# Two normalisations moved from ScalarE to VectorE, a new timetable, and dense products at listed places of TensorE's queue

## The chip, the cores and the metric

One Trainium2 chip, eight cores, one program. Each core computes four of the 32 images and the cores exchange nothing. The metric is the device time of the slowest core in microseconds, taken as a median over runs. PE is TensorE, DVE is VectorE, ACT is ScalarE, POOL is GpSimd and SP is SyncE, whose queue starts nearly all transfers.

## What is computed

Each image is 56 by 56 pixels of 64 channels. It goes through windowed attention with an MLP, then through a linear attention, then through a mixture of eight experts. Cut to what matters:

```python
# x: (32, 56, 56, 64)
y = ln(x); win = roll_and_cut_into_7x7_windows(y)
q, k, v = split_heads(win @ qkv_w.T + qkv_b)                  # 8 heads of 8 channels
p = softmax(q @ k.T / sqrt(8) + rel_bias + mask)
x1 = x + unwindow((p @ v) @ proj_w.T + proj_b)
h = ln(gelu(ln(x1) @ fc1_w.T + fc1_b))                        # 256 hidden
t = x1 + h @ fc2_w.T + fc2_b
u = ln(t)                                                     # linear attention over the image
kv = sum_over_pixels(norm4(k(u)) outer norm4(v(u))) / 3136    # needs the whole image
t = t + u + gelu((q(u) @ kv + u) @ W_proj.T + b)
xn = ln(ln(t)); w, idx = top2(softmax(xn @ Wr + br))          # eight experts
out = t + ... + sum(w_e * (gelu(xn_e @ W1_e + b1_e) @ W2_e + b2_e))
```

`ln` is (x - mean) / sqrt(variance + eps). The change touches the first two of them: `ln(x)` and `ln(x1)`.

## The kernel before, in words

A core's four images are cut into 32 groups `g` of four tiles; a tile is a pair of windows, 98 tokens of 64 channels. Eight groups make an image. A group passes a front (everything up to the sum G for the linear attention, steps from `st1` to `Gs`) and a back (from `lp` to `fin`: output projection, router, 16 half experts `in0` to `in15` with their gelus `h0` to `h15`, four products `out0` to `out3`, the sum `comb`). The back of an image can start only when the fronts of all its eight groups are through (`mixp0` to `mixp3` on PE, `mixd0` to `mixd3` on DVE). So the program has three stages: the first image's fronts alone, then fronts of one image beside backs of the one before, and at the end backs alone.

The order of the work is written out by hand. `FRONT` and `BACK` list, engine by engine, the steps that it does for each group, and `TIMETABLE` gives each step and group an integer. `ORDER` sorts each engine's steps by these integers, and every engine works through its list in order. A step waits for its inputs on semaphores (`now`); a step that isn't ready holds up all behind it on its engine. The same integers decide which of the eight PSUM banks a product gets (`bank_of`, `freed_by`); `take` makes PE wait until the earlier reader of that bank is done. The integers are no times of the chip, and only their order is used.

The first normalisation of a group: DVE takes mean and variance (`st1`, `mv1`, L1214 and L1221), POOL makes the reciprocal deviation `rs` (`r1`, `pw1`, L1505 and L1511) and the product mean times `rs` (`mm1`, L1517), ACT turns its sign and adds one (`n1`, L1650) and then computes `z` tile by tile (step `z`, L1656, four instructions). The second is alike: `st2`, `mv2`, `r2`, `pw2`, `m2` (L1522), `n2` (L1667), and `z2` (L1672, four instructions on ACT). After each, ACT writes the high half (`zh`, `z2h`, L1645), POOL (`zl`, L1527) or DVE (`z2l`, L1292) the low half in float16, and PE transposes both at once (`zT`, `z2T`, L863). The normalisations of u and of the last stage have always run on DVE, with the same instruction that the change uses (L1227, L1383).

Before the first groups some setup steps run once: `w1hi` on ACT (L1681, L1684) and `w1lo` on POOL (L1500) split the experts' weights, `hot` on PE and `pos1` on DVE (L1193) lay out the position bias, and `bi` on POOL (L1490, eight steps of four instructions) adds the mask to it for each of the first eight groups. `stay_awake` (L875) puts 32 dense products, whose results are overwritten, ahead of the query product of group 1.

Of the kernel before, what the change touches and what calls it, by code (L numbers as in the profile page):

```python
# [39 lines left out]
WAKE, WAKE_PRODUCTS = 1, 32  # L40
AWAKE, AWAKE_PRODUCTS = range(2, 11), 0


def constants():
# [15 lines left out]
    for k, v in parts.items():  # L60
# [10 lines left out]
    dve="""pos1 wcen eb st1 mv1 keA ve sb0 sb1 sb2 sb3 mx0 mx1 mx2 mx3 rc on x1 st2 mv2 z2l st30 st31 mv3 t stu mvu u ul kvss kvr  # L71
           kvn Gs mixd0 mixd1 mixd2 mixd3""",
    act="""w1hi n1 z zh zt qs kt exp pt0 pt1 pt2 pt3 os ot n2 z2 z2h z2t ge0 ge1 hnt0 hnt1 uh uts sq sl sd""",
    pool="""w1lo bi r1 pw1 mm1 zl keB sub0 sub1 sub2 sub3 r2 pw2 m2 x1b r3 pw3 ru pwu tu kse""",
# [34 lines left out]
    hot: 2054  # L109
    eoff: 2906  # L110
    csum: 3944
    zT: 4003 4570 5166 5975 9540 10572 12409 13833 15285 18151 19036 20506 22447 23692 25822 32625 34487 37114 40321
        43123 44753 45704 49360 53128 55801 58664 60745 62955 66454 68517 73536 74316
    q: 4142 4892 5381 6936 9759 10973 12548 14996 15904 18457 19412 20970 22588 25670 31735 34422 35829 38784 41199
        43949 47860 49264 52024 54576 57591 60344 62973 65583 68025 71464 74670 75265
    k: 4172 4862 5410 6189 9788 11157 12577 14937 16110 18333 19358 21032 22826 24064 25965 33544 35439 37929 41022
        43262 45639 48637 50737 54199 56415 59504 61981 64656 66828 70628 74071 75764
    v: 4201 4787 5305 6114 9818 11031 12607 13992 16316 18363 19451 21074 22751 25700 31907 34824 36312 39203 42465
        44944 48240 49379 52891 55005 57620 60521 63003 65613 68702 72302 74842 75794
    s0: 4622 5084 6824 7474 10030 11516 12878 15337 16452 18640 19635 22088 23495 29494 32166 34723 36387 39586 42364  # L120
        44465 48472 49919 52232 55496 58262 60663 63318 65688 68602 72656 74936 76610
    s1: 4704 5830 7061 8053 10336 11599 13738 15526 17256 19199 20525 22364 25284 29985 33104 35076 37563 40511 42540
        45557 48555 50643 53200 55719 58439 62187 64471 65837 69537 73016 75450 76897
    pT0: 6549 7696 8659 10711 11755 14589 16158 17420 18866 20745 22889 24891 29691 32946 34517 36850 40145 42639
        45823 48790 51002 52478 56051 57897 61223 63127 66260 69184 72809 75107 76979 78879
    pT1: 6595 7742 8878 10772 11796 14753 16198 17506 18929 20786 22999 24932 29732 32987 34606 36896 40186 42680
        45874 48830 51076 52519 56114 57938 61264 63168 66301 69274 72858 75148 77020 78920
    pT2: 6679 7826 8917 10828 11849 14792 16237 17544 18997 20824 23038 24971 29771 33026 34645 36974 40224 42718
        45921 48871 51152 52558 56152 57976 61302 63206 66340 69312 72896 75186 77059 78958
    pT3: 6723 7870 8956 10867 11895 14831 16276 17638 19057 20875 23105 25016 29810 33064 34683 37021 40281 42771  # L130
# [382 lines left out]
def build(nc, x, cst, wts, brow, w1, w2, amask, rel, out):  # L513
# [7 lines left out]
    with ExitStack() as ctx:  # L521
# [1376 lines left out]
```

## Time and profile before

| | |
|---|---|
| median of 3 runs | 1054.2 us (1051.9 to 1055.1) |
| the profiled execution, its own time | 1057.3 us |
| its span, slowest core (core 3) | 1055.5 us |
| spans of the other cores | 1043.8 to 1052.0 us |
| busy share of the span | PE 87%, ACT 78%, DVE 75%, POOL 62% |
| granted TensorE clock, mean of core 3 | 0.927 of full |
| steps' edges on core 3 | first `zT` at 41 us, last step of the image sums at 276, 489, 710 and 929 us |

A busy PE isn't a PE at its peak: its matmuls are pipelined, and each counts with its latency. The span is cut below at the edges named in the last line: setup to 41 us, first image's fronts to 276, fronts beside backs to 929, backs alone to the end.

### The profile page before, as it was taken

The page shows a single profiled execution, that of the slowest core. Times are in us where ns is not written, and L with a number is a line of the kernel's source. Part 1 is how long each engine was busy: PE and PEld are TensorE (multiplying, and loading weights), DVE is VectorE, ACT ScalarE, POOL GpSimd, SP SyncE. Part 2 cuts the span into 40 slices and gives each one's busy share as a digit, 9 for nine tenths or more (in the row PEclk, how much of TensorE's full clock was granted, in tenths as well). Part 3 has the DMA queues.
Part 4 walks back from the last instruction along what each step waited for, and adds up shares of the span by engine and source line. Part 5 has one row for each costly group of instructions (what it writes and reads, how often), then busy time and mean ns, then how long its engine had stood idle before and what let it go on. Part 6 is the DMA issues. An engine that isn't in the chain of part 4 may idle for free. (4 is left out here: it accounts for less than half of the span.)

```text
span 1055.5 us, 30170 instructions; the slowest of 8 cores (1043.8 to 1055.5 us)
## 1 busy us (share of the span) xinstructions
PE 919.9 (87%) x9876; PEld 609.4 (58%) x9876; DVE 787.8 (75%) x3119; ACT 820.8 (78%) x1775; POOL 657.6 (62%) x1134
## 2 busy tenths in 40 slices
PE   4667987687789999999988999898999999999997
PEld 2446776575655666566655566565556665544543
DVE  4467578889887778888878887788878886775742
ACT  0537578688777989898889989888988898967764
POOL 2598756567476656766766766666765765556532
PEclk9678569889698999999999999999999999989999
DMA  7000000000002201111011111101210112112222
GB/s 170 23 2 9 5 10 6 5 9 7 5 3 71 60 22 40 41 41 41 10 37 36 44 37 44 38 10 40 68 40 11 37 32 67 40 36 71 72 70 74
DMA packets 31078, 39.11 MB, mean 37 GB/s; under 512 B 7364, under 2 KB 30404, under 8 KB 30660
## 3 DMA queue, kind: packets, MB, share of 16 engines
q1 hardware_dynamic: 30924, 37.19, 13.1%
q8 instruction: 81, 1.33, 0.5%
q14 instruction: 73, 0.60, 0.2%
HBM read 33.49 MB, written 3.69 MB: 35 GB/s over the span
## 5 line engine op out<-in xcount | busy, mean ns | idle before, releaser
L1805 ACT ACTIVATE ht<-ps,packed 128x392 f32<-128x392 f32 x512 | 269.2, 594 | 48.3 <-PE ps L1078 41.6
L1088 PE MATMUL ps<-ht,we 128*64 128x392 f32 x1024 | 193.4, 503 | 1.2 <-ACT ht L1805 0.6
L1078 PE MATMUL ps<-xs,we_hi 128*128 128x392 f16 x512 | 172.8, 337 | 12.0 <-ACT ht L1805 3.3
L1078 PE MATMUL ps<-xs,we_lo 128*128 128x392 f16 x512 | 171.7, 335 | 0.0
L1540 POOL TENSOR_TENSOR sc<-sc,mx 113x392 f32<-113x392 f32 x128 | 108.0, 858 | 44.6 <-DVE mx L1260 44.4
L1439 DVE SCALAR_TENSOR_TENSOR yg<-ps,packed,gb 128x392 f32<-128x392 f32 x128 | 77.1, 617 | 51.1 <-DMA gb<-gates 28.3
L1088 PEld LDWEIGHTS ps<-ht,we 128*64 128x64 f32 x1024 | 64.6, 136 | 76.3 <-issue 61.0
L1633 ACT ACT_TABLE_LOAD x70 | 89.8, 1283 | 23.2 <-DVE packed L1186 20.3
L1511 POOL TENSOR_TENSOR rs<-ve,cs 98x4 f32<-98x4 f32 x96 | 98.5, 1026 | 11.3 <-POOL ve L1505 0.4
L1078 PEld LDWEIGHTS ps<-xs,we_hi 128*128 128x128 f16 x512 | 51.4, 100 | 75.9 <-issue 24.2
L927 PE MATMUL ps<-cs,pr 113*98 113x113 f32 x512 | 73.9, 301 | 9.8 <-DVE sc L1255 5.8
L1639 ACT ACTIVATE pt<-ps 98x392 f32<-98x392 f32 x128 | 59.5, 501 | 22.1 <-PE ps L927 21.8
L1255 DVE TENSOR_TENSOR sc<-ps,bias 113x392 f32<-113x392 f32 x128 | 67.1, 554 | 10.5 <-PE ps L916 5.2
L927 PEld LDWEIGHTS ps<-cs,pr 113*98 113x98 f32 x512 | 61.0, 149 | 18.8 <-DVE sc L1255 7.5
L1505 POOL TENSOR_TENSOR ve<-mv,cs 98x4 f32<-98x4 f32 x96 | 22.4, 234 | 77.6 <-DVE mv L1221 77.1
L916 PE MATMUL ps<-kexp,qs 32*64 32x196 f32 x1024 | 63.3, 368 | 7.5 <-DVE kexp L1238 1.5
L1260 DVE TENSOR_REDUCE mx<-sc 113x8 f32<-113x392 f32 x128 | 67.9, 550 | 0.7
L1078 PEld LDWEIGHTS ps<-xs,we_lo 128*128 128x128 f16 x512 | 50.8, 99 | 19.8 <-issue 1.9
L1299 DVE BATCH_NORM_STATS2 st<-hid 98x6 f32<-98x256 f32 x128 | 46.1, 412 | 16.9 <-ACT hid L1738 16.6
L996 PE MATMUL ps<-packed,hnt 128*98 128x64 f32 x512 | 53.8, 262 | 1.6 <-ACT hnt L1639 1.3
L996 PEld LDWEIGHTS ps<-packed,hnt 128*98 128x98 f32 x512 | 51.1, 178 | 6.3 <-issue 3.3
L1602 POOL TENSOR_TENSOR yg<-yg 128x392 f32<-128x392 f32 x32 | 33.0, 1030 | 33.0 <-DVE yg L1439 33.0
(209 smaller groups left out, 2285.3 us busy)
## 6 DMA issues: line engine op xcount, KB each, us to landing
gb<-gates SPq DMA_DIRECT2D x128, 196.0 KB, 3.8
xg<-in_x SPq DMA_DIRECT2D x32, 98.0 KB
out_y<-yo SPq DMA_DIRECT2D x32, 98.0 KB
bias<-in_rel SPq DMA_DIRECT2D x1, 1200.5 KB, 12.0
bias<-in_w SPq DMA_DIRECT2D x2, 512.0 KB
packed<-in_wts SPq DMA_DIRECT2D x1, 871.5 KB, 8.4
gb<-in_amask SPq DMA_DIRECT2D x2, 300.1 KB
we<-in_w SPq DMA_DIRECT2D x1, 512.0 KB
```

The costliest lines, as they stand in the source:

```text
L916: last = pe.matmul(bank(f"s{pair}{half}", g)[C * w:C * (w + 1), 4 * WA * t2:4 * WA * (t2 + 1)], qs[chans, WA * t:WA * t + C], kexp[chans, ...
L927: last = pe.transpose(bank(f"pT{t}", g)[0:TOK, 128 * hp:128 * hp + ROWS], pr[0:ROWS, 2 * pair + half, 4 * WA * t2 + TOK * hp2:4 * WA * t2 ...
L996: last = pe.matmul(bank("fc2", g)[0:TOK, C * t:C * (t + 1)], hnt[:, t, h, :], wf2[:, h, :], start=(h == 0), stop=(h == 1))
L1078: last = pe.matmul(bank(f"in{b}", g)[:, 0:GTOK], we1[half][:, 128 * b:128 * (b + 1)], xs[:, g.j % 2, :], start=(half == 0), stop=(half == 1))
L1088: last = pe.matmul(bank(f"out{p}", g)[C * e:C * (e + 1), 0:GTOK], we2[:, b, :], ht[:, b % 8, :], start=(h == 0), stop=(h == 1), skip_group ...
L1255: dve.tensor_tensor(sc[0:ROWS, i, :], bank(f"s{i // 2}{i % 2}", g)[0:ROWS, 0:HEADS * WA], bias[0:ROWS, 4 * (g.j % GROUPS) + i, :], ALU.add ...
L1260: dve.tensor_reduce(mx[0:ROWS, i, :], sc[0:ROWS, i, :].rearrange("p (h k) -> p h k", k=WA), AX, ALU.max)\
L1439: dve.scalar_tensor_tensor(out=yg[:, p, :], in0=bank(f"out{p}", g)[:, 0:GTOK], scalar=be2[:, p:p + 1], in1=gb[:, p, :], op0=ALU.add, op1=A ...
L1511: pool.tensor_tensor(rs[L][:, g.j % 2, :], ve[L][:, g.j % 2, :], k("minushalf")[0:TOK], ALU.pow)\
L1540: pool.tensor_tensor(s, s, mx[0:ROWS, i, :].unsqueeze(2).to_broadcast([ROWS, HEADS, WA]), ALU.subtract)\
L1633: act.add_instruction(mybir.InstLoadActFuncSet(act_func_set_id=TABLES[functions], name=f"I-{nc.next_id()}", engine=mybir.EngineType.Activa ...
L1805: act.activation(ht[:, b % 8, :], bank(f"in{b}", g)[:, 0:GTOK], ACT.Gelu, bias=be1[:, b:b + 1], scale=1.0 / WSCALE).then_inc(S["h_ready"], 1)
```

## The change

The integers of `TIMETABLE` are all new. Steps `z` and `z2` are DVE's now; `n1`, `n2` and `m2` are gone; `mm1` has two instructions where it had one, because the subtraction on DVE wants mean minus one deviation. The dense products stand where the table `AWAKE` lists them (41 places, 201 products), inside `take`, so ahead of the waits of the step that they belong to: 173 of them in the fronts of groups 0 to 11, 11 at `xnT` and `logit` of group 24, and 17 ahead of the last `comb`. The 32 of before are gone.

```diff
-WAKE, WAKE_PRODUCTS = 1, 32
-AWAKE, AWAKE_PRODUCTS = range(2, 11), 0
...
-    zT: 4003 4570 5166 5975 9540 10572 12409 13833 15285 18151 19036 20506 22447 23692 25822 32625 34487 37114 40321
...
+AWAKE = """
+    G: 3x4
+    comb: 31x17
...
+    onT: 0x6 1x12 2x6 3x7
...
+    zT: 2x10 3x10
+"""
...
+            dense = ident.bitcast(BF16)
+            for _ in range(PRODUCTS.get((use, g.n), 0)):
+                eng.matmul(bank(use, g)[:, 0:256], dense[:, 0:128], dense, start=True, stop=True)
...
+            def ln1n(g):
+                now(dve, "zlo_ready", g, -1)
+                now(dve, "mean_1", g)
+                for t in range(GT):
+                    last = dve.tensor_scalar(z[:, t, :], xg[:, g.j % XBUF, C * t:C * (t + 1)], less[:, g.j % 2, 1, t:t + 1],
+                                             rs["1"][:, g.j % 2, t:t + 1], ALU.subtract, ALU.mult)
+                last.then_inc(S["z_ready"], 1)
...
+            def z2n(g):
+                now(dve, "z2lo_ready", g, -1)
+                normalize(g, "2", z2, lambda t: x1[:, t, :], "z2_ready")
...
-                pool.tensor_tensor(less[:, g.j % 2, 0, :], mv["1"][:, g.j % 2, :, 0], rs["1"][:, g.j % 2, :], ALU.mult).then_inc(S["mean_1"], 1)
...
+                pool.tensor_tensor(less[:, g.j % 2, 0, :], ve["1"][:, g.j % 2, :], rs["1"][:, g.j % 2, :], ALU.mult).then_inc(S["mean_1"], 1)
+                now(pool, "mean_1", g, 0, 0)
+                pool.tensor_tensor(less[:, g.j % 2, 1, :], mv["1"][:, g.j % 2, :, 0], less[:, g.j % 2, 0, :], ALU.subtract)\
+                    .then_inc(S["mean_1"], 1)
...
-            def normalize1(g):
-                now(act, "zlo_ready", g, -1)
-                now(act, "shift_1", g)
```

Three places show how the order moves. The first is POOL right after setup. In a row, before (`ve`, `rs`, `less` are `r1`, `pw1`, `mm1`; `we_lo` is `w1lo`; `zhl` is `zl`):

```order
L1505 TENSOR_TENSOR ve<-mv,cs 98x4
L1500 TENSOR_TENSOR we_lo<-bias,we_hi 128x2048
L1511 TENSOR_TENSOR rs<-ve,cs 98x4
L1517 TENSOR_TENSOR less<-mv,rs 98x4
L1527 TENSOR_TENSOR zhl<-z,zhl 98x4x64
```

And after, from the second group's `less` on:

```order
L1540 TENSOR_TENSOR less<-mv,less 98x4
L1546 TENSOR_TENSOR zhl<-z,zhl 98x4x64
L1525 TENSOR_TENSOR ve<-mv,cs 98x4
L1531 TENSOR_TENSOR rs<-ve,cs 98x4
L1538 TENSOR_TENSOR less<-ve,rs 98x4
L1540 TENSOR_TENSOR less<-mv,less 98x4
L1525 TENSOR_TENSOR ve<-mv,cs 98x4
L1531 TENSOR_TENSOR rs<-ve,cs 98x4
L1538 TENSOR_TENSOR less<-ve,rs 98x4
L1540 TENSOR_TENSOR less<-mv,less 98x4
L1520 TENSOR_TENSOR we_lo<-bias,we_hi 128x2048
L1546 TENSOR_TENSOR zhl<-z,zhl 98x4x64
```

The first group's `zl` stands ahead of `w1lo` now, where it stood behind it. A little further on, POOL's first two `bi` steps stand in one run of eight instructions, where `zl` of group 2 stood between them.

The second place is DVE, from the once-only steps to the first score work (`ht` is `pos1`, `we` is part of `eb`, `kexp` is `keA`, `vexp` is `ve`, `sc` is `sb`). Before:

```order
L1206 TENSOR_SCALAR we<-we 128x1024
L1208 TENSOR_SCALAR brb<-brb 98x8
L1209 TENSOR_TENSOR packed<-ps,packed 128x16
L1200 SCALAR_TENSOR_TENSOR packed<-ps,packed 128x64 x2
L1238 TENSOR_TENSOR kexp<-kt,cs 128x392
L1246 TENSOR_TENSOR vexp<-ps,cs 98x64x8
L1238 TENSOR_TENSOR kexp<-kt,cs 128x392
L1255 TENSOR_TENSOR sc<-ps,bias 113x392 x2
```

After:

```order
L1222 BN_STATS st<-xg 98x6 x4
L1229 BN_AGGR mv<-st 98x2 x4
L1201 COPY ht<-ps 8x490 x4
L1201 COPY ht<-ps 8x441
L1214 TENSOR_SCALAR we<-we 128x1024
L1216 TENSOR_SCALAR brb<-brb 98x8
L1217 TENSOR_TENSOR packed<-ps,packed 128x16
L1208 SCALAR_TENSOR_TENSOR packed<-ps,packed 128x64 x2
L1254 TENSOR_TENSOR kexp<-kt,cs 128x392
L1262 TENSOR_TENSOR vexp<-ps,cs 98x64x8
L1247 TENSOR_SCALAR z<-xg,less,rs 98x64 x4
L1254 TENSOR_TENSOR kexp<-kt,cs 128x392
```

`pos1` stands behind the statistics of group 3 (it stood behind those of group 2), and the `z` of group 2 stands between `ve` and the second `keA`.

The third place is PE at the same time (`zT` is L863 and then L883, q and k L881 and then L895, v L902 and then L914, scores L916 and then L928, the dense products L875 and then L741). Before:

```order
L902 MATMUL ps<-wa_split,zt 98x64 x16
L881 MATMUL ps<-zt,wa_split 64x196 x4
L875 MATMUL ps<-cs 128x256 x32
L881 MATMUL ps<-zt,wa_split 64x196 x4
L916 MATMUL ps<-kexp,qs 64x196 x8
L863 MATMUL ps<-ident,zhl 128x98 x4
```

After:

```order
L914 MATMUL ps<-wa_split,zt 98x64 x16
L895 MATMUL ps<-zt,wa_split 64x196 x8
L741 MATMUL ps<-cs 128x256 x11
L928 MATMUL ps<-kexp,qs 64x196 x8
L741 MATMUL ps<-cs 128x256 x10
L883 MATMUL ps<-ident,zhl 128x98 x4
L741 MATMUL ps<-cs 128x256 x3
L914 MATMUL ps<-wa_split,zt 98x64 x16
```

The dense products stand in small lots ahead of steps that wait for a copy or a softmax part, and no longer in one lot ahead of a product that others wait for.

## Rows read from the trace of the kernel before

**Rows 1.** Busy time by stretch, core 3: PE, PEld, DVE, ACT, POOL, granted clock.

```profile
150.00:200.00 50.00, 38.56 (x504) 32.28 (x504) 43.55 (x160) 36.75 (x78) 28.74 (x46) 0.84 0.03 8
...
41.00:276.00 235.00, 180.90 (x2376) 146.19 (x2373) 172.53 (x593) 159.68 (x355) 159.97 (x233) 0.78 0.02 7
276.00:929.00 653.00, 600.03 (x6638) 392.01 (x6634) 525.20 (x2144) 571.11 (x1227) 421.70 (x754) 0.97 0.13 37
...
929.00:1055.00 126.00, 118.03 (x784) 58.13 (x783) 69.28 (x296) 81.56 (x177) 61.26 (x123) 0.97 0.24 67
```

**Rows 2.** PE alone, one stretch at each clock: busy time, granted clock.

```profile
139.00:156.00 17.00, 15.12 (x112) 0.51 0.01 3
...
166.00:180.00 14.00, 11.63 (x192) 0.98 0.03 8
```

**Rows 3.** One line's instructions: ns shortest/median/longest (fc1, 256 columns).

```profile
L976 PE MATMUL ps<-wf_split,z2t x256: 270/273/448, 92.7 to 897.9; 128*98 128x256 f16 x128
```

**Rows 4.** Groups of instructions, whole span: busy us, mean ns, idle before.

```profile
L1672 ACT ACTIVATE z<-x,shift,rs 98x64 f32<-98x64 f32 x128 | 46.1, 435 | 2.1 <-ACT shift L1667 0.4
...
L1656 ACT ACTIVATE z<-xg,less,rs 98x64 f32<-98x64 f32 x128 | 46.0, 438 | 1.0 <-ACT less L1650 0.4
...
L1227 DVE TENSOR_SCALAR u<-tt,mvu,rsu 98x64 f32<-98x64 f32 x128 | 40.7, 380 | 0.5 <-POOL rsu L1511 0.4
...
L1667 ACT ACTIVATE shift<-shift 98x4 f32<-98x4 f32 x32 | 6.8, 212 | 0.0
...
L1650 ACT ACTIVATE less<-less 98x4 f32<-98x4 f32 x32 | 6.4, 204 | 0.0
```

**Rows 5.** Busy by stage of single lines: L1656, then L1672 (ACT), then L1227 (DVE).

```profile
41.00:276.00 235.00, 18.64 (x52) 0.78 0.02 7
276.00:929.00 653.00, 25.92 (x72) 0.97 0.13 37
...
41.00:276.00 235.00, 14.37 (x40) 0.78 0.02 7
276.00:929.00 653.00, 31.71 (x88) 0.97 0.13 37
...
41.00:276.00 235.00, 10.39 (x36) 0.78 0.02 7
276.00:929.00 653.00, 30.33 (x92) 0.97 0.13 37
```

**Rows 6.** One line's instructions: ns shortest/median/longest (DVE's u normalisation).

```profile
L1227 DVE TENSOR_SCALAR u<-tt,mvu,rsu x128: 279/305/1317, 127.6 to 910.7; 98x64 f32<-98x64 f32 x128
```

**Rows 7.** Timeline of the program's start: start us, us, instruction, idle before.

```profile
31.05 2.89 DVE L1193 COPY ht<-ps 8x490 f32<-8x490 f32 x5
...
34.52 3.81 POOL L1500 TENSOR_TENSOR we_lo<-bias,we_hi 128x2048 f16<-128x2048 f32 x1
...
40.76 0.51 PE L863 MATMUL ps<-ident,zhl 98*128 98x98 f16 x4 [6.69 <-POOL zhl L1527]
...
47.06 3.65 POOL L1490 TENSOR_TENSOR bias<-ht,gb 113x392 f32<-113x392 f32 x4
```

**Rows 8.** Timeline near 64 us: a DVE instruction beside POOL's bias tiles.

```profile
63.77 6.27 DVE L1238 TENSOR_TENSOR kexp<-kt,cs 128x392 f32<-128x392 f32 x1 [7.18 <-ACT kt L1639]
...
65.98 3.64 POOL L1490 TENSOR_TENSOR bias<-ht,gb 113x392 f32<-113x392 f32 x4
```

**Rows 9.** Timeline: the 32 dense products of before.

```profile
51.63 3.67 PE L875 MATMUL ps<-cs 128*128 128x256 bf16 x32
```

**Rows 10.** Who PE waited for, 276 to 929 us: total us, times, longest.

```profile
PE ps L863 <- DVE z2hl L1292: 7.9, 12, 1.3
...
PE ps L1078 <- ACT ht L1805: 3.3, 6, 1.5
```

**Rows 11.** Timeline of ACT around a table load.

```profile
538.36 1.28 ACT L1633 ACT_TABLE_LOAD   x1
539.65 0.31 ACT L1760 ACTIVATE kvlog<-kvss 98x128 f32<-98x128 f32 x1
```

More of the change, by code:

```diff
@@ L70 @@
     pe="""hot csum eoff zT q k v s0 s1 pT0 pT1 pT2 pT3 o0 o1 o2 o3 oT onT proj z2T fc10 fc11 hT0 hT1 fc2 uT kv G mixp0 mixp1 mixp2 mixp3""",
[L71 to L74, printed above, removed]
+    dve="""pos1 wcen eb st1 mv1 z keA ve sb0 sb1 sb2 sb3 mx0 mx1 mx2 mx3 rc on x1 st2 mv2 z2 z2l st30 st31 mv3 t stu mvu u ul kvss kvr kvn Gs
+           mixd0 mixd1 mixd2 mixd3""",
+    act="""w1hi zh zt qs kt exp pt0 pt1 pt2 pt3 os ot z2h z2t ge0 ge1 hnt0 hnt1 uh uts sq sl sd""",
+    pool="""w1lo bi r1 pw1 mm1 zl keB sub0 sub1 sub2 sub3 r2 pw2 x1b r3 pw3 ru pwu tu kse""",
     sp="""pos ld""",
@@ new lines @@
+    sto: 31005 32292 34626 36808 40431 42957 45099 48327 51286 55242 58088 60893 63518 65921 68880 72218 74585 76225
+        78363 82416 84199 86463 87426 90317 91333 92093 93809 94745 96056 97330 98600 99650
+"""
+AWAKE = """
+    G: 3x4
+    comb: 31x17
+    fc10: 4x3 8x2
+    fc2: 0x4 1x6 4x2 8x4
+    hT0: 0x7 1x2 2x5 5x6
+    hT1: 8x2
+    k: 0x6 6x2 9x2
+    kv: 6x4
+    logit: 24x4
+    oT: 4x1 7x4
+    onT: 0x6 1x12 2x6 3x7
+    pT0: 0x2 1x3
+    proj: 1x2 3x4
+    s00: 1x11 5x11 10x2 11x3
+    s10: 8x4
+    v: 2x3
+    xnT: 24x7
+    z2T: 1x1 6x2 7x6 8x2
+    zT: 2x10 3x10
@@ L488 @@
+"""
+PRODUCTS = {}
+for _entry in AWAKE.strip().split("\n"):
+    _use, _, _counts = _entry.partition(":")
+    for _count in _counts.split():
+        _n, _products = _count.split("x")
+        PRODUCTS[_use.strip(), int(_n)] = int(_products)
 DUE = {}
@@ L567, in build @@
         less = sb("less", [TOK, 2, 2, GT])
-        shift = {L: sb(f"shift{L}", [TOK, 2, 2, GT]) for L in "2ux"}
         z = sb("z", [TOK, GT, C])
@@ L869, in ln1n @@
                 split_transposes(bank("zT", g), zhl, "zT_psum")
-            def stay_awake(use, g):
-                dense = ident.bitcast(BF16)
-                for _ in range(AWAKE_PRODUCTS if g.n in AWAKE else WAKE_PRODUCTS if g.n == WAKE and use == "q" else 0):
-                    pe.matmul(bank(use, g)[:, 0:256], dense[:, 0:128], dense, start=True, stop=True)
             def channels(dst, first, signal):
@@ L971, in fc1 @@
                 now(pe, "z2T_ready", g)
-                if half == 0:
-                    stay_awake("fc10", g)
                 for t in (2 * half, 2 * half + 1):
@@ L1007, in kv @@
                 now(pe, "uT_ready", g)
-                stay_awake("kv", g)
                 for t in range(GT):
@@ L1502, in rstd @@
             def rstd(g, L):
-                now(pool, f"rstd_{L}", g, -2)
+                now(pool, "mean_1" if L == "1" else f"rstd_{L}", g, -2)
                 now(pool, f"meanvar_{L}", g)
@@ L1608, in gather @@
                     pool.tensor_tensor(y[:, 0, :], y[:, 0, :], y[:, 2, :], ALU.add).then_inc(S["y_sum"], 1)
-            steps = dict(m2=lambda g: mean_by_scale(g, "2", rs["2"][:, g.j % 2, :], "rstd_2"), mm1=mean_scaled, zl=split_low, bi=bias_tiles, w1lo=experts_low, keB=expand_keys, x1b=add_bias, tu=ut_, kse=deviation_eps, ohp=pick_parts, gate=gates)
+            steps = dict(mm1=mean_less, zl=split_low, bi=bias_tiles, w1lo=experts_low, keB=expand_keys, x1b=add_bias, tu=ut_, kse=deviation_eps, ohp=pick_parts, gate=gates)
             for L in "123ux":
```

789 lines of the change are left out of this document (377 added, 412 removed).

## The prediction

> **What bounds the kernel now.** I read the busy time by stretch first [rows 1]. From 41 to 276 us, the first image's fronts alone, nobody is full: PE is busy 77%, DVE 73%, ACT 68%, POOL 68%, and the granted clock is 0.78. From 276 to 929 us PE is busy 92%, ACT 87% (571.1 of 653), DVE 80%, and the clock is 0.97. From 929 us on PE is busy 94% with nothing else near it. So the last stage is PE's, the middle one is shared by PE and ACT, and the first is held by chains from engine to engine and by the clock. The clock at 0.78 means that TensorE ran at 1.2 GHz for twice 0.22 of the 235 us, or 103 us, and at 2.4 GHz for the rest.
>
> What 1.2 GHz costs there is seen in two stretches [rows 2]: PE is busy 15.12 of 17 us (89%) at the low level and 11.63 of 14 (83%) at the high one. An fc1 product takes 273 ns by the median and 448 at most [rows 3], 1.64 times as long. The rate of work is so 0.89 / 1.64 = 0.54 at the low level against 0.83 at the high one, and each microsecond of low clock that becomes high saves 1 - 0.54 / 0.83 = 0.35 us. All 103 us would be worth 36 us.
>
> **The normalisations.** ACT loses 256 large instructions, 46.0 and 46.1 us, and 64 small ones, 6.4 and 6.8 us [rows 4], 105 us in all of its 821. DVE gets 256 instructions of the form that it has at L1227: 40.7 us per 128 [rows 4], 81 us on top of 788. POOL gets one more small instruction in `mm1` and loses the one of `m2`, nothing on balance. By stage [rows 5]: 52 + 40 = 92 of them stand from 41 to 276 us. At the 0.289 us each of L1227 in that stage (10.39 for 36) DVE gets 26.6 us and stands at 199 of 235, 85%; ACT falls by 33.0 us and some 5 us of small ones, to 52%. From 276 to 929 us it is 72 + 88 = 160, at 0.330 us each (30.33 for 92) 53 us, and DVE stands at 578 of 653, 88.5%; ACT falls by 57.6 and some 8 us to 505, 77%. The highest DVE share that the trace shows over 50 us is 43.55, 87% [rows 1]. So the middle stage gives up one near bound and gets another of the same height, while PE at 92% stays. The latency of one chain changes little: `z2` loses one POOL step and one ACT step of 0.2 us each, and 4 instructions of 435 ns become 4 of 380.
>
> What PE waited for in the middle stage bears this out [rows 10]: the largest item is DVE's low half of z2, 7.9 us in 12 waits, which has `z2` ahead of it, and one for ACT's gelus, 3.3 us in 6. PE was idle 53 us there in all. The upper end of what a freer ACT can give is those 53 us, the lower end is below nothing, because DVE is loaded. I take 3 us, near nothing, because the waits for DVE were the larger ones and DVE is what gets the load.
>
> **The start.** Before, the first transposes of PE started at 40.76 us after 6.69 us of waiting for POOL's `zl`, and POOL was in `w1lo`, 3.81 us from 34.52 us, and then in two steps of the next groups [rows 7]. Now `zl` of group 0 stands ahead of `w1lo`, and its `z` doesn't stand behind ACT's `w1hi`. PE can start `zT` when its own setup products end, at 40.76 - 6.69 = 34.1 us. That is 6.7 us earlier. But `pos1` on DVE, at 31.05 us before, now waits for one more load and its statistics, about 3 us, and POOL's bias tiles need what it writes. They started at 47.06 us, since `zl` of group 1 stood ahead of them, and have room: with the chain 3 us later than it could have been, they still can start some 3 to 4 us earlier than they did. Everything of a group behind the scores needs them. So the start lies between 3 us lost, if the tiles follow `pos1` at once, and 6.7 us gained; I take 4, since in [rows 7] the tiles came 13 us after `pos1` and not right behind it.
>
> **The dense products.** 32 took 3.67 us [rows 9], 0.115 us each. The 173 of them in the first stage are 20 us of PE time. PE was idle 235 - 181 = 54 us there, so they fill 0.37 of its waits, if they fall into waits. I let the low clock shrink by the same share: 0.37 x 103 x 0.35 = 13 us; with DVE at 85% and rising, 12. The bounds: nothing, or with all products at the wrong place a loss of 20 us; and 36 us if the low clock goes altogether. I stay near the lower third because PE isn't what most of the stage waits for. The 32 of before stood ahead of a query product that others waited for and are gone, 3.67 us at most, which I leave in the 12. The 11 at group 24 and the 17 ahead of the last `comb` are 3 us at places where PE waits for DVE or POOL; nothing.
>
> **Whether DVE leaves room for this.** With 16 us less the first stage is 219 us long, and DVE has 199 us to do in it. Some 5.7 us of its old busy time is one `keA` that took 6.27 us beside POOL's bias tiles [rows 8] where its like take under 0.6; without that it is 193, 88%. It is the same share as in the middle stage and one above the 87% of the busiest 50 us. This is why I take no more than 16 us.
>
> **Table loads.** The new order needs 68 of them instead of 70. Each is 1.28 us, and the next instruction starts 0.01 us behind it [rows 11], so that is 2.6 us of ACT, off the path, and nothing in the sum. The Trainium skill (ScalarE: Activation LUTs, section "What ACT_TABLE_LOAD costs") puts a switch of tables at about 2.66 us, because a drain follows the load. By that page it would be 5.3 us of ACT. The trace shows no such drain behind the load at 538.36 us.
>
> **The sum.** 12 + 4 + 3 = 19 us off the profiled execution's 1057.3 us gives 1038.3. That execution lies 3.1 us above the median of its three runs, 1054.2, so I forecast 1035 us, and 1024 to 1047 for this case: the lower end with 24 us of the clock's 36, the upper with the clock or the start giving nothing.
>
> **Rivals.**
>
> *DVE becomes the bound, and the kernel is slower.* In the middle stage DVE was busy 80%, and the trace never shows it above 87% for 50 us. If the order and the waits around it don't let it rise above 84%, the 578 us of its work take 688 us instead of 653: 35 us lost, 16 to 19 won, and the time is 1071 us. The point from which it decides is 578 / (653 + 16) = 86.4%: below that share the kernel gets slower. For it: the trace shows what a DVE instruction of this kind suffers. L1227 takes 305 ns by the median and up to 1317 [rows 6], and the `keA` of [rows 8] was held 6.27 us on DVE while POOL had two bias steps and a `keB`; a `z` now stands at just such a place, beside eight bias instructions in one run. Against it: the later stages have no bias tiles, and the mean of 380 ns that I used holds these delays already. The Trainium skill (GPSIMD Engine Reference, sections "1. Specifications" and "8. Key points") says that POOL shares its SBUF interfaces with VectorE and contends with VectorE's instructions in a two-port mode or with two SBUF inputs; it speaks against bringing the normalisations to DVE. By that rule the eight bias steps of 3.65 us could each hold one `z` for their whole length, 29 us on DVE in the first stage, and the 16 us won there would be lost again. Chance of this rival 0.20.
>
> *The freer ACT is worth far more.* ACT was at 87% in the middle stage with a steady row of gelus, and PE idle 53 us. If half of that goes, 26 us, the time is 1054 - 16 - 26 = 1012 us. For it: ACT loses 66 us there, the largest single change of load in the kernel. Against it: [rows 10], where PE waits for DVE more than for ACT. Chance 0.15.
>
> *It doesn't do what it says.* The waits on the chip aren't where the list foresees them, the dense products fall partly on PE's path, the granted clock stays near 0.78 in the first stage, and the start's gain is lost at the bias tiles. Then the 12 and the 4 are gone, and it is 1051 to 1055 us. For it: PE's queue is in order, and a product laid into a wait that has ended costs 0.115 us each, or twice that at the low clock. Against it: PE was idle 54 us in that stage, more than twice what the products need. Chance 0.15.
>
> **How the numbers follow.** The forecast has 0.50, the rivals 0.20, 0.15 and 0.15. The range should leave out no more than 2 in 10. From 1014 to 1063 it holds the forecast, the third rival, half of the second and a third of the first: 0.50 + 0.15 + 0.08 + 0.07 = 0.80. A measurement of this kernel can tell about 0.3% from no change, 3 us. Faster by more than that, below 1051.0 us: the forecast's 0.50 but for 0.02, the second rival's 0.15 and 0.05 of the third, 0.68. Within it: 0.02 and 0.10 of the third, 0.12. Slower: 0.20.
>
> **What would show it.** In the changed kernel's profile: the first `zT` on PE near 34 us instead of 40.8; the last step of the first image's sums near 260 us instead of 276, with a granted clock of about 0.86 between; DVE at 85 to 88% and ACT near 77% from there on, in a middle stage of about 650 us; `z` and `z2` at 300 ns median and 330 to 380 mean; a last stage of 126 us as before. Wrong would be the forecast if the clock of the first stage stays at 0.78, if the first stage isn't shorter although the clock rose (then DVE holds it), or if the middle stage is more than 10 us away from 653 either way.

## The result and the profile after

The changed kernel takes 1048.7 us (median of 8 runs, 1046.3 to 1052.7) against 1052.6 us for the kernel before on the same chip (median of 7). An execution in which the cores of one die fall to a lower clock is some per cent longer, and such executions enter no time or ratio here. The ratio is 0.9957, with a 95% interval of 0.9936 to 0.9977: faster by 0.43%, 4.5 us. The direction held, and so did the outer range of 1014 to 1063 us. The range of the forecast's own case, 1024 to 1047 us, was missed, and so was the size: 19 us were forecast.

The profiled execution took 1046.25 us, 11 us less than the 1057.3 us of the one before. That is not the gain: single executions of one kernel differ by several us (1046.3 to 1052.7 for the changed one), and each is timed by its slowest core. This is why the stages below are medians of the eight cores. Spans and granted clocks of the changed kernel, its slowest and its fastest core:

```profile
core 7: 1044.5 us, clock 0.959
...
core 2: 1036.5 us, clock 0.958
```

Before, the cores had clocks of 0.927 to 0.939. The first section of the page gives busy time, share of the span and instructions:

```profile
PE 925.9 (89%) x10045; PEld 605.4 (58%) x10045; DVE 861.5 (82%) x3375; ACT 728.9 (70%) x1453; POOL 659.4 (63%) x1134
```

DVE went from 788 to 861.5 us of busy time and ACT from 821 to 729. So the load did move. Busy time by stretch, core 7 of the changed kernel, the stretches cut at its own edges (columns as in [rows 1]):

```profile
41.00:266.00 225.00, 182.07 (x2518) 143.86 (x2510) 199.64 (x690) 124.86 (x240) 156.38 (x229) 0.88 0.02 7
266.00:916.00 650.00, 596.20 (x6582) 384.90 (x6580) 568.14 (x2291) 512.14 (x1021) 421.62 (x747) 0.98 0.14 37
916.00:1044.00 128.00, 122.31 (x830) 60.55 (x827) 68.04 (x299) 82.35 (x178) 61.54 (x126) 1.00 0.25 67
```

Against [rows 1] the clock of the first stage is 0.88 instead of 0.78. The stage ends at 266 us instead of 276, but [rows 1] are of the slowest core of before. Core 7 of before ended its first stage at 268 us, and the same stretch reads there:

```profile
40.00:268.00 228.00, 177.52 (x2374) 143.51 (x2372) 173.00 (x594) 158.93 (x355) 160.62 (x233) 0.79 0.02 7
268.00:928.00 660.00, 604.96 (x6642) 395.27 (x6642) 528.16 (x2146) 571.52 (x1228) 421.56 (x754) 0.97 0.14 36
```

DVE's share of the first stage rose from 76% to 89% (199.64 of 225), and ACT's fell from 70% to 55%. In the middle stage DVE has 87% and ACT 79%. The table is worked out from the traces, in us. Each edge is the median of the eight cores: the start of the first `zT` on PE, and the end of the first image's last step `mixd3` on DVE. The next columns are the differences to the same edge of the second, third and fourth image, and from there to the end of the last `comb` on PE. "Low clock" is the time at 1.2 GHz between the first `zT` and the end of the first image. Three kernels were profiled twice and have two rows, which agree within 2 us in each stage. The rows below the third kernel are the experiments of the next section.

```
                          first zT  image 1 ends   +2     +3     +4   last  low clock
before                      39.7      269.4      213.1  224.0  217.9  123.0    97
before, again               39.5      268.0      213.2  224.8  217.6  121.2    89
after                       34.2      265.5      210.9  230.7  209.5  121.4    56
after, again                33.1      266.4      211.6  232.0  209.6  121.7    60
after, no dense             33.7      276.5      210.6  228.7  211.4  122.9   119
after, no dense, again      33.5      274.7      210.9  228.4  210.2  122.2   111
before, start               34.0      265.4      213.8  223.2  218.6  120.3    84
before, dense               40.0      265.8      213.9  223.4  216.9  119.9    55
before, start and dense     33.2      261.0      213.8  224.2  218.3  119.9    56
before, moved to DVE        41.6      286.8      225.4  225.3  221.8  122.1   107
after, moved back to ACT    34.7      274.0      224.5  242.9  217.2  121.2    73
after, a quarter            33.7      260.6      206.3  225.8  204.3  121.2    57
before, a quarter           40.0      260.0      206.4  213.4  214.5  120.6    66
after, twice                33.6      289.6      224.6  244.5  215.6  121.2    89
```

The first stage ends 4 us earlier (2 in the second profiles) where 16 were forecast. The middle stage became 4 us shorter (2 in the second profiles) where 3 were forecast, in three uneven parts: the second image -2, the third +7, the fourth -8. The last stage moved by less than the profiles of one kernel differ. So nearly all that is missing is missing in the first stage, although `zT` starts 5.5 to 6.4 us earlier and 30 to 40 us of low clock are gone there.

What PE waited for in the first stage shifted from ACT to DVE. The largest items from 41 to 266 us, core 7 of the changed kernel (us in total, times, longest):

```profile
PE ps L928 <- DVE kexp L1254: 6.6, 6, 1.7
PE ps L883 <- DVE z2hl L1312: 5.1, 5, 1.7
PE ps L994 <- ACT hid L1729: 2.5, 5, 1.1
```

The same view of core 7 before, whose largest item is ACT's and whose waits for DVE's `keA` (`kexp`) are few:

```profile
PE ps L948 <- ACT os L1639: 5.7, 6, 2.6
...
PE ps L916 <- DVE kexp L1238: 2.1, 2, 1.5
```

And what DVE waited for in that stretch, first before, then after:

```profile
DVE kexp L1238 <- ACT kt L1639: 20.2, 6, 7.2
```

```profile
DVE kexp L1254 <- ACT kt L1658: 2.0, 1, 2.0
```

Before, DVE stood idle ahead of `keA` for ACT's copy of the keys, 20.2 us in 6 waits. Now it is DVE that is late at `keA`: PE waits for it 6.6 us in 6 waits. The sums of such items on PE, from 41 to 265 us on core 7: before, 20.1 us for DVE and 23.1 for ACT; after, 24.8 for DVE and 13.5 for ACT. The fall for ACT is there on every core looked at, the rise for DVE is not: core 2 had 27.2 us for DVE before and 24.9 after.

The chain of work says it more plainly. From the end of the first image it can be followed back, at each step to what released it, as far as the semaphores tell. From 41 us on (medians of the eight cores, worked out from the traces) it runs before through PE for 96 us, DVE 36, ACT 39 and POOL 23. In the changed kernel it runs through DVE for 105 us, PE 37, ACT 10 and POOL 0. The second profiles give 41 and 102 us for DVE.

What a normalisation costs on DVE stands in the groups of the changed kernel (L1247 is `z`, the first row of L1235 is `z2`, the second `u`; columns as in [rows 4]):

```profile
L1247 DVE TENSOR_SCALAR z<-xg,less,rs 98x64 f32<-98x64 f32 x128 | 50.7, 458 | 3.0 <-POOL less L1540 2.5 <-POOL zhl L1546 0.5
L1235 DVE TENSOR_SCALAR z<-x,mv,rs 98x64 f32<-98x64 f32 x128 | 47.3, 432 | 1.7 <-POOL rs L1531 1.5 <-issue 0.2
...
L1235 DVE TENSOR_SCALAR u<-tt,mvu,rsu 98x64 f32<-98x64 f32 x128 | 41.9, 389 | 0.6 <-POOL rsu L1531 0.3
```

The means of 458 and 432 ns are close to those that ACT had for the same work, 438 and 435 [rows 4]. Together they are 98 us of DVE, not 81. By stage, DVE's time on L1247 alone:

```profile
33.00:265.00 232.00, 21.93 (x48) 0.88 0.03 8
265.00:920.00 655.00, 26.76 (x72) 0.98 0.14 37
```

That is 457 ns each in the first stage, where the forecast used 289, and 372 ns in the middle, where it used 330. With `z2`, which the same count puts at 17.0 us for 40, the moved work is 39 us of DVE in the first stage, not 26.6. Most of the difference is in the timeline of DVE and POOL there (start us, us, instruction):

```profile
21.90 0.98 DVE L1247 TENSOR_SCALAR z<-xg,less,rs 98x64 f32<-98x64 f32 x4 [2.05 <-POOL less L1540]
...
40.22 7.68 POOL L1510 TENSOR_TENSOR bias<-ht,gb 113x392 f32<-113x392 f32 x8 [0.20 <-DMA ht<-by_head]
...
40.96 3.05 DVE L1247 TENSOR_SCALAR z<-xg,less,rs 98x64 f32<-98x64 f32 x4
...
50.78 3.52 DVE L1247 TENSOR_SCALAR z<-xg,less,rs 98x64 f32<-98x64 f32 x4
...
52.40 3.65 POOL L1510 TENSOR_TENSOR bias<-ht,gb 113x392 f32<-113x392 f32 x4
```

Four `z` take 0.98 us alone, and 3.05 and 3.52 us with POOL's bias tiles beside them for all or part of the time. By their own durations, which overlap a little, the 8 `z` of the first stage that meet a bias tile have a mean of 1.29 us and the 40 others one of 0.36. That is 7.4 us, of the 8 by which `z` exceeds 48 times 289 ns. Net of what others gained (the `keA` of [rows 8] is 2.57 us at most on this core now), DVE's busy time in the first stage grew by about 27 to 33 us on core 7.

### The profile page after: what moved, and what is told of

Its sections match the earlier page's. It is cut to its first block, busy times and chain, and to the rows that moved or that the text cites. A ratio compares the mean times of both kernels' runs of the same rounds, so it can differ in the third digit from the quotient of the medians.

```text
span 1044.5 us, 30312 instructions; the slowest of 8 cores (1036.5 to 1044.5 us)
## 1 busy us (share of the span) xinstructions
PE 925.9 (89%) x10045; PEld 605.4 (58%) x10045; DVE 861.5 (82%) x3375; ACT 728.9 (70%) x1453; POOL 659.4 (63%) x1134
## 4 chain that ended last, share of the span: by engine, by line
PE 39%; DVE 26%; issue 9%; ACT 7%; DMA 7%; POOL 2%; SPq 1%; DVEq 0%; POOLq 0%; ACTq 0%
PE ps L1096 11%; PE ps L1086 9%; DMA gb<-gates 4%; PE ps L1005 3%; PE ps L928 2%; DVE z L1235 2%; DVE sc L1271 2%; DVE u L1235 2%; ACT ht L1796 2%; DVE z L1247 2%; PE ps L939 2%; DVE mx L1276 2%; DVE xn L1403 2%; DVE st L1319 2%; ACT L1652 2%
## 5 line engine op out<-in xcount | busy, mean ns | idle before, releaser
L1096 PE MATMUL ps<-ht,we 128*64 128x392 f32 x1024 | 196.6, 506 | 4.6 <-ACT ht L1796 3.5
L1086 PE MATMUL ps<-xs,we_hi 128*128 128x392 f16 x512 | 169.6, 331 | 10.8 <-ACT ht L1796 4.8
L1086 PE MATMUL ps<-xs,we_lo 128*128 128x392 f16 x512 | 168.3, 329 | 0.0
L1559 POOL TENSOR_TENSOR sc<-sc,mx 113x392 f32<-113x392 f32 x128 | 108.6, 864 | 50.5 <-DVE mx L1276 49.8
L1652 ACT ACT_TABLE_LOAD x68 | 87.2, 1283 | 24.2 <-DVE packed L1194 18.9
L1086 PEld LDWEIGHTS ps<-xs,we_hi 128*128 128x128 f16 x512 | 50.5, 99 | 73.3 <-ACT ht L1796 20.3
L928 PE MATMUL ps<-kexp,qs 32*64 32x196 f32 x1024 | 64.9, 376 | 12.5 <-DVE kexp L1254 6.6
L939 PE MATMUL ps<-cs,pr 113*98 113x113 f32 x512 | 66.8, 275 | 9.8 <-ACT pt L1658 2.8
L1658 ACT ACTIVATE pt<-ps 98x392 f32<-98x392 f32 x128 | 57.0, 497 | 11.0 <-PE ps L939 10.3
L939 PEld LDWEIGHTS ps<-cs,pr 113*98 113x98 f32 x512 | 52.8, 135 | 19.3 <-ACT pt L1658 4.2
L928 PEld LDWEIGHTS ps<-kexp,qs 32*64 32x64 f32 x1024 | 38.4, 147 | 27.9 <-issue 17.7
```

Of the source, the lines that this page charges most:

```text
L928: last = pe.matmul(bank(f"s{pair}{half}", g)[C * w:C * (w + 1), 4 * WA * t2:4 * WA * (t2 + 1)], qs[chans, WA * t:WA * t + C], kexp[chans, ...
L939: last = pe.transpose(bank(f"pT{t}", g)[0:TOK, 128 * hp:128 * hp + ROWS], pr[0:ROWS, 2 * pair + half, 4 * WA * t2 + TOK * hp2:4 * WA * t2 ...
L1086: last = pe.matmul(bank(f"in{b}", g)[:, 0:GTOK], we1[half][:, 128 * b:128 * (b + 1)], xs[:, g.j % 2, :], start=(half == 0), stop=(half == 1))
L1096: last = pe.matmul(bank(f"out{p}", g)[C * e:C * (e + 1), 0:GTOK], we2[:, b, :], ht[:, b % 8, :], start=(h == 0), stop=(h == 1), skip_group ...
L1559: pool.tensor_tensor(s, s, mx[0:ROWS, i, :].unsqueeze(2).to_broadcast([ROWS, HEADS, WA]), ALU.subtract)\
L1652: act.add_instruction(mybir.InstLoadActFuncSet(act_func_set_id=TABLES[functions], name=f"I-{nc.next_id()}", engine=mybir.EngineType.Activa ...
```

## The experiments

Two explanations stood against each other. By the first, the dense products and their clock bring what was forecast, and DVE's new load takes it back. By the second, the low clock costs much less than was thought, and the products bring little. In the cuts of code below, long lines are cut at their right end, and "..." stands for lines left out.

**Without the dense products.** Order and assignment of the changed kernel, no dense product at all.

```diff
-            for _ in range(PRODUCTS.get((use, g.n), 0)):
+            for _ in range(0):
```

> The changed kernel with all 201 dense products left out, everything else as it is. It asks what the dense products give. The clock is expected to fall back: low clock between the first zT and the end of the first image's sums from 56 us (median of the cores) to about 95. Theory A (the prediction's price, 0.35 us for each us of low clock): the first stage ends 14 us later, at 279, and the kernel takes about 1062 us. Theory B (VectorE holds the first stage, so the clock is worth little): the first stage ends 0 to 5 us later, and the kernel takes 1049 to 1053 us.

Measured: 1056.8 us, ratio to before 1.0035 (1.0015 to 1.0055). Against the changed kernel's 0.9957 the products are worth 0.78%, 8.2 us. That lies between what the two theories had. The first stage ends 11.0 us later (8.3 in the second profiles of both) with 63 and 51 us more of low clock, where 39 were expected. That is 0.17 us of time for one us of low clock. The stretch on core 6:

```profile
33.00:276.00 243.00, 178.88 (x2316) 145.94 (x2315) 209.93 (x679) 123.63 (x237) 163.34 (x234) 0.75 0.03 7
```

The clock falls to 0.75, lower than before's 0.79. So the new order without its products is slower than the old kernel, which has its 32: its first stage ends 7 us later in spite of a start 6 us earlier. The products bring 8 to 11 us, close to the 12 of the forecast, but they start from a worse place.

**The start alone.** Before, with four integers changed, so that the first group's `n1`, `z`, `zh` and `zl` come ahead of the once-only steps on ACT and POOL.

```diff
-    n1: 3367 3378 4192
+    n1: 2310 3378 4192
...
-    z: 3394 4267 4850
+    z: 2320 4267 4850
...
-    zh: 3472 4345 4934
+    zh: 2330 4345 4934
...
-    zl: 3905 4489 5055
+    zl: 2910 4489 5055
```

> The kernel before with four integers changed: n1, z and zh of group 0 ahead of w1hi on ScalarE, zl of group 0 ahead of w1lo on GpSimd. It asks what the earlier start alone is worth. Theory C (a start is a shift, and all behind it moves with it): first zT near 34 us instead of 39.7, first exp 3 to 6 us earlier, the first stage ends 3 to 6 us earlier than 269.4, the kernel near 1049 us. Theory D (the first stage is held by engines' loads and the order, and swallows it): first exp earlier by up to 6, the first stage ends within 2 us of 269.4, the kernel 1052 to 1055 us.

Measured: 1052.4 us, ratio 0.9989 (0.9975 to 1.0004). `zT` starts at 34.0 us and the first stage ends at 265.4, 4.0 us earlier than in the first profile of before and 2.6 earlier than in the second; the forecast had 4. The whole time shows 1.1 us, and its interval takes in no change at all.

**The dense products alone.** Before, with the changed kernel's table of products in place of the 32.

```diff
-AWAKE, AWAKE_PRODUCTS = range(2, 11), 0
+AWAKE = """
+    G: 3x4
+    comb: 31x17
...
+    zT: 2x10 3x10
+"""
...
+            for _ in range(PRODUCTS.get((use, g.n), 0)):
+                eng.matmul(bank(use, g)[:, 0:256], dense[:, 0:128], dense, start=True, stop=True)
...
-                stay_awake("q", g)
```

> The kernel before with the 201 dense products of the table AWAKE at the same steps and groups instead of its 32, all else as before. The changed kernel without them ended its first stage 11 us later with 63 us more of low clock, 0.17 us for each. If that price holds and the products find waits in this order too: low clock of the first stage from 97 to some 55 us, the stage ends 7 us earlier, the kernel near 1046 us. If they were only right for the waits of the new timetable: low clock stays above 80 us, and the kernel is at 1052 us or slower.

Measured: 1050.9 us, ratio 0.9971 (0.9941 to 1.0002), an interval that just takes in no change. 42 us of low clock are gone (97 to 55), as much as the forecast wanted, and the first stage ends 3.6 us earlier, half of the 7 expected: 0.09 us each (0.06 against the second profile of before).

**Start and products.** Both edits together, nothing moved.

> The two before it together. If start and dense products add up: the first stage ends near 257 to 260 us, and the kernel takes 1040 to 1043 us, faster than the changed kernel (1048.7), with no work moved to VectorE. If the first stage swallows the start: as with the dense products alone, 1046 us.

Measured: 1046.8 us, ratio 0.9943 (0.9925 to 0.9961). The time is the one expected if the first stage swallows the start. But the first stage doesn't: it ends at 261.0 us, 8.4 us earlier, about the sum of the two parts (4.0 and 3.6). Against the start alone it is 4.4 us for 28 us of low clock, 0.16 each. Two stretches of its core 0:

```profile
33.00:262.00 229.00, 181.38 (x2533) 145.04 (x2534) 173.61 (x618) 159.59 (x357) 166.01 (x239) 0.87 0.03 8
262.00:918.00 656.00, 603.11 (x6612) 395.59 (x6611) 522.62 (x2135) 569.23 (x1224) 420.95 (x749) 0.96 0.13 37
```

This is the closest comparison with the changed kernel: the same early start within 1 us, the same table of products, the same 56 us of low clock. What differs is the move and its order. The first stage ends 4.5 us earlier here (5.4 against the second profile), with DVE at 76%, and the chain back from its end runs through DVE for 39 us, PE 72, ACT 38 and POOL 38, where the changed kernel's has 105 of DVE. The middle stage is 5 us longer here (656.3 against 651.1 and 653.2). So the move with its order loses some 5 us in the first stage and wins 3 to 5 in the middle. This kernel has the whole gain of the change, without a normalisation moved. The intervals of the two overlap, so neither is shown to be the better one; its time is the lowest of the kernels that do the whole work.

**The move alone.** The order of before for all other steps, `z` and `z2` taken from ACT to DVE, in the places where ACT had them by the timetable.

```diff
+            def ln1n(g):
+                now(dve, "zlo_ready", g, -1)
+                now(dve, "mean_1", g)
+                for t in range(GT):
+                    last = dve.tensor_scalar(z[:, t, :], xg[:, g.j % XBUF, C * t:C * (t + 1)], less[:, g.j % 2, 1, t:t + 1],
...
+            def z2n(g):
+                now(dve, "z2lo_ready", g, -1)
+                normalize(g, "2", z2, lambda t: x1[:, t, :], "z2_ready")
...
-            def mean_scaled(g):
...
+            def mean_less(g):
```

> The kernel before with only the move: z and z2 on VectorE at the integers that they had on ScalarE, mm1 with two instructions, the small steps gone; its own timetable and its 32 dense products. It asks what the move alone does. Theory B: the first image's fronts end 5 to 10 us later than 269.4 (median of the cores), and the kernel is slower than before, about 1065 us. Theory A: the first stage within 3 us of before, and the middle stage a little shorter, 1050 to 1055 us.

Measured: 1093.8 us, ratio 1.0378 (1.0347 to 1.0409), 40 us slower, where the dearer theory had 11: 17.4 in the first stage, 17.5 in the middle. Busy time of core 4:

```profile
42.00:287.00 245.00, 185.31 (x2389) 147.91 (x2388) 208.76 (x692) 128.18 (x243) 160.42 (x234) 0.77 0.02 6
287.00:960.00 673.00, 606.34 (x6582) 397.87 (x6582) 569.92 (x2275) 512.81 (x1017) 421.62 (x745) 0.95 0.13 36
```

DVE has the same work there as in the changed kernel (208.76 against 206.6 us from 33 to 265), at 85% of a longer stage.

**The move undone.** The changed kernel's order, `z` and `z2` back on ACT.

```diff
-    dve="""pos1 wcen eb st1 mv1 z keA
+    dve="""pos1 wcen eb st1 mv1 keA
...
-    act="""w1hi zh zt qs kt exp pt0 pt1 pt2 pt3 os ot z2h
+    act="""w1hi n1 z zh zt qs kt exp pt0 pt1 pt2 pt3 os ot n2 z2 z2h
```

> The changed kernel with the move undone: its timetable and its dense products, but z and z2 on ScalarE at the integers that they have on VectorE, with the small steps n1, n2 and m2 just ahead of them. Theory B: the first stage ends some 5 to 8 us earlier than 265.5, since VectorE is freed of 27 us there and ScalarE has room; the whole depends on ScalarE in the middle stage, 1040 to 1055 us. Theory A: the first stage ends where it does now or later, and the middle stage, whose list was laid out for a freer ScalarE, is 5 to 20 us longer: 1055 to 1070 us.

Measured: 1091.0 us, ratio 1.0328 (1.0280 to 1.0377). By the ratios that is 3.7%, 39 us, slower than the changed kernel, and neither theory had it. By the profiles it is 8.5 us in the first stage and 33.5 in the middle. So each order fits only its own assignment, and what a move is worth can't be read from a move with the order held: the same move comes out as 40 us lost in one order and 39 us won in the other.

**A quarter of the work on DVE.** The changed kernel, `z` and `z2` for only one of the four token tiles of a group; the other three quarters of both hold a constant, so this part of the computation is left out.

```diff
-                for t in range(GT):
+                for t in range(1 if L == "2" else GT):
...
-                for t in range(GT):
+                for t in range(1):
```

> The changed kernel with three of the four instructions of each z and z2 on VectorE left out, so that these parts of z and z2 keep a constant and the output isn't the reference's. It takes 192 of the 256 added instructions from VectorE, some 61 us, and nothing from anybody else. Theory B (VectorE holds the first and the middle stage): the first stage ends 8 us earlier or more, at 257 or before, and the kernel takes 1025 us or less. Theory A (VectorE has room, the chain or PE hold it): the first stage ends within 3 us of 265.5, the kernel within 8 us of 1049.

Measured: 1028.1 us, ratio 0.9760 (0.9730 to 0.9789), 20.6 us under the changed kernel, between the two theories. Core 3:

```profile
33.00:261.00 228.00, 186.82 (x2555) 148.46 (x2555) 191.53 (x643) 127.78 (x245) 166.71 (x239) 0.87 0.03 8
261.00:897.00 636.00, 595.09 (x6588) 385.95 (x6588) 537.29 (x2170) 512.00 (x1019) 420.19 (x745) 0.98 0.14 38
```

The changed kernel, core 7, with the first stage cut where it starts there:

```profile
33.00:265.00 232.00, 185.36 (x2532) 145.96 (x2531) 206.64 (x694) 127.10 (x244) 163.96 (x235) 0.88 0.03 8
265.00:920.00 655.00, 601.20 (x6628) 388.21 (x6627) 570.62 (x2302) 514.43 (x1024) 422.18 (x749) 0.98 0.14 37
```

DVE lost 15 and 33 us, and the stages lost 4.9 and 14.7: 0.33 and 0.44 us for each us of DVE.

**A quarter of the work on ACT.** The same in the kernel before, where ACT does it; again three quarters of `z` and `z2` are left out.

> The kernel before with three of the four instructions of each z and z2 left out on ScalarE, so that these parts keep a constant and the output isn't the reference's. It takes 192 instructions, some 69 us, from ScalarE, and nothing from anybody else. It asks what ScalarE's load is worth on the path, as the run with a quarter of them on VectorE asked it for VectorE (20 us of 61, 0.33 for each). If ScalarE's load costs as much: 21 us or more of 69, 1031 us or less, nearly all of it in the middle stage. If ScalarE has slack that VectorE doesn't have: less than 10 us, 1044 us or more.

Measured: 1024.0 us, ratio 0.9722 (0.9689 to 0.9756), 29.3 us less. Core 4:

```profile
40.00:260.00 220.00, 171.46 (x2343) 137.67 (x2344) 168.93 (x579) 134.91 (x282) 159.24 (x234) 0.82 0.02 7
260.00:894.00 634.00, 593.08 (x6630) 390.77 (x6628) 525.34 (x2137) 532.21 (x1102) 421.94 (x752) 0.97 0.14 38
```

ACT lost 24 and 39 us, and the stages 9.4 and 20.7: 0.39 and 0.53 for each us of ACT. The chain is also shorter in both of these kernels, so the prices hold load and latency together. In this one 31 us of low clock went too, in the one before none. ACT's time comes out dearer than DVE's by about a fifth by the stages, but by the whole times it is 0.46 against 0.43, so a difference isn't shown.

**Twice the work on DVE.** The changed kernel computes `z` and `z2` twice, once into a spare tile.

```diff
+                for t in range(GT if L == "2" else 0):
+                    dve.tensor_scalar(spare_z2[:, t, :], tiles(t), mv[L][:, g.j % 2, t, 0:1], rs[L][:, g.j % 2, t:t + 1],
+                                      ALU.subtract, ALU.mult)
```

> The changed kernel with each z and z2 computed on VectorE a second time, just ahead of the real one, into a buffer that nobody reads. The output is the same, and VectorE gets 256 more instructions, some 81 us. It asks what adding load costs, where the run with a quarter of the instructions asked what taking away gives (21 us of 61, 0.34 for each). If the price is the same both ways: 27 us, 1076 us. If adding into a list that was laid out for less costs more: 40 us or more, 1090 us or slower. If VectorE had room after all: 10 us or less.

Measured: 1110.8 us, ratio 1.0562 (1.0530 to 1.0594), some 63 us over the changed kernel. Core 7:

```profile
34.00:290.00 256.00, 195.87 (x2519) 156.89 (x2518) 231.33 (x791) 127.40 (x243) 166.75 (x242) 0.81 0.03 7
290.00:975.00 685.00, 609.20 (x6648) 394.75 (x6646) 609.50 (x2472) 519.31 (x1029) 423.97 (x750) 0.97 0.13 35
```

DVE got 25 and 39 us more, and the two stages 24 and 34. Each us that is added costs 0.9 to 1.0, twice or more of what a us taken away gives back. This price too holds more than load: the second computation stands ahead of the real one and makes each group's chain longer, and there are 33 us more of low clock. DVE stands at 90% and 89% here, the highest shares of any kernel in this case.

**Second profiles.** Before, the changed kernel, and the changed kernel without dense products once more, to see how far the stages of one profiled execution can be trusted.

> The kernel before, unchanged, for a second trace: how far the ends of the stages and the low clock of the first stage differ from execution to execution. Expected: the medians of the eight cores within 2 us of the first trace's (269.4 us for the first stage's end), low clock 85 to 100 us.

> The changed kernel, unchanged, for a second trace. Expected: the first stage's end within 2 us of 265.5, low clock 50 to 60 us, middle stage 651 us within 3.

> The changed kernel without dense products, for a second trace. Expected: the first stage's end at 276 us within 3, low clock 110 to 120 us; then the 7 us by which this order without dense products is behind the kernel before in the first stage, in spite of its earlier start, are no chance of one execution.

Measured: 1055.2, 1048.6 and 1060.0 us, one execution each, stages in the table above. The end of the first stage moved by 1.4, 0.9 and 1.8 us between the two profiles of a kernel, the time at low clock by 4 to 8 us.

## Why the prediction missed its size

**Whether DVE leaves room.** This step failed. It said that "DVE has 199 us to do in it", in the first stage, that this is 88% without the long `keA`, and that 88% "is the same share as in the middle stage". So 26.6 us more on DVE took 1 us off the forecast, from 13 to 12. The share came out as foreseen, 89% (199.64 of 225 us on core 7). What failed is that a stage with DVE at this share has no price. The moved work was also under-sized, 39 us and not 26.6: the price was taken from `u`, which in the first stage never stands beside POOL's bias tiles.

What the move with its order cost there is seen in two comparisons. With start, products and low clock alike it is 4.5 us (5.4 by the second profile): 261.0 us against 265.5 and 266.4. Without the new products it is 11.1 and 9.3 us, 265.4 against 276.5 and 274.7, but there the new order has 27 to 35 us more of low clock, some 5 us at the 0.17 below. Both give about 5 us for the move and its order at the same clock. How much of these 5 us is DVE's load itself, and how much the other places that all steps have in the new order, stays open. The prices of load don't narrow it. A us of DVE is worth 0.33 us taken away and 0.97 us (24 for 25) added, ACT's relief of 34 us 0.39 each. The 27 to 33 us that DVE got are so between 9 and 32 us lost against 13 won: anything from 4 won to 19 lost. That DVE is what the first stage now waits for rests on its 89%, on the 105 us of the chain that run through it where 36 did before, on PE's waits for it, and on the doubled work, which cost its full length, though not by load alone.

**The clock and the dense products.** The second step that failed, by its price. The clock rose as foreseen, from 0.79 to 0.88 on core 7, forecast 0.86. The forecast's price of 0.35 us for each us of low clock was too high by a factor of two or more: the runs give 0.17 in the new order, and 0.16 (with the early start) and 0.06 to 0.09 (without it) in the old. It was worked out as if PE's own rate set the stage [rows 2]; PE was idle 22% of it (50.5 of 228 us), and part of what it does faster it then waits. In the old order the products gave 3.6 or 4.4 us where 12 were forecast. In the new order they gave 8 to 11, near the 12, but that is owed to a second error: without the products the new order has 111 to 119 us of low clock, not the 97 of before, so there was more to take away. I had also counted with the slowest core, which had 103 us of low clock and ended at 276; the median core had 97 and ended at 269.

**The start.** It held: `zT` at 34.2 and 33.1 us, forecast 34, and the four integers alone end the first stage 4.0 us earlier (2.6 against the second profile), forecast 4. In the whole time this gain isn't clear of noise.

**The middle stage.** Forecast -3, measured -4 and -2, DVE at 87% (forecast 88.5) and ACT at 79% (77). The reading that one near bound is exchanged for another agrees with the prices, which are too wide to prove it: 59 us off ACT at 0.53 are 31 us won, 40 us onto DVE between 0.44 and 0.87 (34 for 39) are 18 to 35 lost. It is made up of +7 us in one image and -8 in another, which the forecast didn't see; which step of the third image is late was not followed further.

**The last stage and the table loads.** Nothing forecast and nothing seen beyond the scatter; 68 loads of 1283 ns.

**The sum by these runs.** First stage: -4.0 for the start, -4.4 for the products, +4.5 for the move with its order, so -3.9. This is one way through the runs, and it adds up by construction. The other, with the products last, is -4.0, +11.1 and -11.0. Against the forecast's -4, -12 and 0 each way has both failed steps in it, and only their shares differ. With -4 (-2) in the middle it is 4 to 8 us by the first two stages of the profiled executions, and 4.5 by the ratio of all runs.

**The rivals.** That DVE becomes the bound and the kernel slower: DVE did become what the chain runs through, but in the first stage, and it took back only a part of the gain. In the middle the share came out at 87%, just past the 86.4% of that rival's point, and the stage didn't get longer. That a freer ACT is worth far more: no; ACT's time has a price, 29 us in the quarter experiment, but little of it is left once DVE has the load: in the first stage of core 7, 9.6 us of PE's waits for ACT went and 4.7 us for DVE came. That the change doesn't do what it says: it did, the clock rose and `zT` started early. The sentence on what would show it had the case, "if the first stage isn't shorter although the clock rose (then DVE holds it)"; it should have had a price and a larger chance.

## What to carry to other kernels

In a stage of chains from engine to engine, price a load from its first microsecond: here each us taken off an engine that was busy 70 to 89% of the time gave 0.33 to 0.53 us, and each us laid onto the fullest one cost up to a whole one. Price the low clock by a run and not by the matmuls' own rate. Take the duration of a moved instruction from the place where it will stand and from what runs beside it there, and take stages from the median core, not from the slowest one. Before moving work between engines try the small edits by themselves: four integers and a table of dense products gave all that the whole change gave.

## What the runs showed of the hardware

- Four 98x64 `z` instructions on DVE take 0.98 us alone and 3.05 to 3.52 us where POOL's 113x392 bias tiles run beside them. The longest single `z` on core 7 took 4.2 us. It started 0.3 us after a bias step of four instructions, and POOL's `keB` followed that step at once:

```profile
100.14 3.65 POOL L1510 TENSOR_TENSOR bias<-ht,gb 113x392 f32<-113x392 f32 x4
100.44 4.87 DVE L1247 TENSOR_SCALAR z<-xg,less,rs 98x64 f32<-98x64 f32 x4
103.74 0.85 POOL L1551 TENSOR_TENSOR kexp<-kt,cs 128x392 f32<-128x392 f32 x1
```

  A `keA`, 0.56 us by the median, took 6.6 us on core 5 of the kernel with the early start alone. One row for `z` over the whole run (ns shortest/median/longest):

```profile
L1247 DVE TENSOR_SCALAR z<-xg,less,rs x128: 278/309/4197, 21.9 to 778.6; 98x64 f32<-98x64 f32 x128
```

  The Trainium skill (GPSIMD Engine Reference, sections "1. Specifications" and "8. Key points") says that POOL shares its SBUF interfaces with VectorE and contends with VectorE's instructions in a two-port mode or with two SBUF inputs. The trace agrees in kind: `z` has a mean of 1.29 us beside a bias tile and 0.36 otherwise; in which mode `z` ran no run shows. The reading of it in the first rival, 29 us on DVE in the first stage, was too dear: 48 `z` cost 22 us there instead of 14.
- In this first stage, where PE waits 22% of the time, TensorE at 1.2 GHz cost 0.06 to 0.17 us for each us at that level, where the two stretches of [rows 2], read for PE alone, gave 0.35.
